# Layer-0 edges: GpSimd's row gathers kept at most four steps ahead instead of eight

## The chip, the cores and the metric

The kernel runs on one core of one Trainium2 chip. The metric is the device time of one execution in microseconds. Before the change it is 8455.34 us, the median of three executions (8423.16, 8455.34 and 8462.91).

## What is computed

Two layers of a graph network over 12500 nodes and 200000 edges. The part that matters is the message pass of layer 0:

```python
up0 = h0 @ W_up0;  up1 = einsum('ncx,cd->ndx', h1, W_up1)      # a table row of 4*64 floats for each node
r = silu(edge_rbf @ M1); r = silu(r @ M2); r = silu(r @ M3)    # for each edge
tpw = (r @ M4).reshape(-1, 4, C)
x0, x1 = up0[snd], up1[snd]                                    # rows gathered by source node
m0e = tpw[:, 0] * x0 * sh0 + tpw[:, 3] * einsum('ecx,ex->ec', x1, sh1) * inv3
m1e = tpw[:, 1] * x0 * sh1 + tpw[:, 2] * x1 * sh0
msg0 = segment_sum(m0e, rcv);  msg1 = segment_sum(m1e, rcv)    # edges are sorted by receiver
```

After it come linear maps, a polynomial and a normalisation, and then layer 1, two graph attention layers over the same edges.

## The kernel before, in words

The program is a series of stages. `head` writes the table of node rows to HBM; `layer0_edges` does the edges of layer 0; `stitch` and the later stages use what it wrote. The change touches `layer0_edges` alone, which in the profiled execution lasts from about 213 us to about 2837 us.

The edges are cut in tiles of 128. Four tiles are a step, eight steps are an iteration, and there are 49 iterations, so 392 steps and 1568 tiles (1563 of which have edges to gather for). The engines share the work so:

- GpSimd issues one indirect DMA for each tile (L585): 128 rows of 1 KB of the table, by the tile's source nodes, into the ring of row buffers `gb`. The ring has room for eight steps, 32 tiles. Before the four gathers of a step it waits on the semaphore `use`.
- TensorE makes the edge weights: one of the radial layers in most steps (L597, L602, into `pm`), then `paths` (L609, into `pt`), and it sums the messages of a step into `po` with a selection matrix (`sums`, L619).
- ScalarE does the SiLU of the radial layers (L661), builds the selection matrices (L666, L673), scales `pt` (L679) and evacuates `po` into `ost` (L685).
- VectorE makes the messages: in each step eight operations, L762 first, then L729 (the total of the step before), L766, L742 (the dot products of the next step, which is the first reader of that step's gathered rows), L769, L745, L774 and L749. L774 is the last to read the rows of its step; it raises `use` by one.
- SyncE stores `ost` to HBM (L545) and loads edge features (L536, L539).

VectorE, TensorE, ScalarE and SyncE run the 48 first iterations as a loop; GpSimd's are written out. All waits are on semaphores, of which TensorE raises three: `mm` after a radial layer, `pt` after `paths` and `sum` after `sums`. ScalarE waits for each of them, and through `pt` and ScalarE's scaling so does VectorE.

In the code `Signal.at(i, k)` is the value of a semaphore once step `k` (1 to 8) of iteration `i` has raised it, and `back=1` goes one iteration, eight steps, back. `s_use` starts with a base of eight, so that a wait for a step before the first is met from the beginning (the last of the eight is given once VectorE has cleared its buffers, at L720).

Of the kernel before, what the change touches and what calls it, by code (L numbers as in the profile page):

```python
# [81 lines left out]
def program(nc, a, out):  # L82
# [3 lines left out]
    with top:  # L86
# [52 lines left out]
        with ExitStack() as c:  # L139
            q.upper = sb(c, "upper", [P, P])  # L140
            q.lastpos = sb(c, "lastpos", [P, T])
            q.whole = sb(c, "whole", [P, T])
            q.node_id = sb(c, "node_id", [P, P], I32)
            q.cut_idx = sb(c, "cut_idx", [P, P], I32)
            q.cut_f = sb(c, "cut_f", [P, P])
            q.upto = sb(c, "upto", [P, P])
            q.src = sb(c, "src", [P, T], I32)
            head(nc, q)
            layer0_edges(nc, q)
            cleared(nc, q)  # L150
            stitch(nc, q)
# [318 lines left out]
def layer0_edges(nc, q):  # L470
# [5 lines left out]
    B = 4  # L476
    K = 2 * B
    BOTH = 3
    with ExitStack() as c:
        m1 = sb(c, "m1", [4 * R, 2 * HID])  # L480
        m23 = sb(c, "m23", [2 * HID, 2, 2 * HID])
# [28 lines left out]
        s_use = Signal(q.sem("use"), per=K, ahead=1)  # L510
# [18 lines left out]
        with nc.Block() as block:  # L529
# [48 lines left out]
            @block.gpsimd  # L578
            def _(eng):
                def body(i, last):  # L580
                    for k in range(1, K + 1):
                        eng.wait_ge(s_use.sem, s_use.at(i, k, back=1))
                        eng.nop(nofuse=True)
                        for j in range(filled(last, k)):
                            eng.indirect_dma_start(out=gb[:, group(k), half(k) + j, 0:4, :].rearrange("p a c -> p (a c)"), out_offset=None,  # L585
                                                   in_=q.table0[:, :],
                                                   in_offset=bass.IndirectOffsetOnAxis(ap=q.src[:, (i * K + k - 1) * 4 + j:(i * K + k - 1) * 4 + j + 1], axis=0)).then_inc(s_g[k - 1].sem, 16)
                for i in range(SB):
                    body(i, i == SB - 1)

            @block.tensor
            def _(eng):
# [19 lines left out]
                def sums(i, k):  # L612
# [3 lines left out]
                    for j in range(4):  # L616
                        parted = [msg[:, k % 4, j, :, :]] if j < BOTH else [msg[:, k % 4, j, :, :], tmp[:, k % 4, j, :, :]]
                        for y in parted:
# [93 lines left out]
            def _(eng):  # L712
# [12 lines left out]
                def total(i, k):  # L725

                    eng.wait_ge(s_use.sem, s_use.at(i, k))
                    m = msg[:, k % 4, 0:BOTH, :, :]
                    eng.tensor_tensor(m, m, tmp[:, k % 4, 0:BOTH, :, :], ALU.add).then_inc(s_msg.sem, 1)  # L729

# [1283 lines left out]
```

## Time and profile before

| what | value |
|---|---|
| median of the runs | 8455.34 us (8423.16 to 8462.91) |
| span of the profiled execution | 8387.7 us |
| VectorE busy in the span | 5313.3 us (63%) |
| GpSimd busy in the span | 5479.5 us (65%) |
| TensorE matmul busy | 2475.3 us (30%) |
| ScalarE busy | 2244.0 us (27%) |
| first and last gather of the stage | 213.2 and 2790.2 us |

The span runs from the first to the last instruction of the profiled execution. The profile has no further time for that execution; the median of the runs is 67.6 us above the span, which is what lies around it together with the spread of the runs. Shares over the whole span say little here, since the stages have different limits; the stage of the layer-0 edges is to be read by itself. A gather is an instruction of GpSimd, shown with the time GpSimd worked on it, and the transfer that it starts is in the rows of DMA. In a row, what stands in square brackets is how long the engine had been idle and what ended that.

### The profile page before, as it was taken

To read this page: it belongs to the slowest core of one execution; us is meant where nothing else is said; L and a number is where in the kernel's file an instruction comes from. 1 tells how busy PE (TensorE), PEld (TensorE's weight loads), DVE (VectorE), ACT (ScalarE), POOL (GpSimd) and SP (SyncE) were. 2 spreads that over 40 slices of the span, in tenths; PEclk is the share of its full clock that TensorE was granted. 3 is DMA by queue.
4 is the path that set the end of the run, shared out by engine and by line. 5 is a ranking of instruction groups with operands and counts; after the bars stand their busy time and mean duration, and the time that the engine had idled before them with its cause. 6 is when DMAs were issued, how large, how long until landed. Compare 5 with 4: busy or idle time off the path is not lost. (4 is left out here: it accounts for less than half of the span.)

```text
span 8387.7 us, 62428 instructions
## 1 busy us (share of the span) xinstructions
PE 2475.3 (30%) x11337; PEld 1696.4 (20%) x11337; DVE 5313.3 (63%) x9727; ACT 2244.0 (27%) x5114; POOL 5479.5 (65%) x5324
## 2 busy tenths in 40 slices
PE   5777677777777485000000000014000000000000
PEld 4444444444444264000000000003000000000000
DVE  6777788877777476465555555653355555565556
ACT  3666677766766352000000000002000000000002
POOL 4777677776777446666666666646666666666664
PEclk8888889988988698555555555557555555555555
DMA  7555555555555457565655555643555555555566
GB/s 236 160 162 163 155 170 169 171 164 160 169 168 164 121 151 204 172 192 184 189 179 187 181 186 181 189 153 93 151 186 185 181 184 184 186 185 187 182 191 219
DMA packets 791709, 1466.03 MB, mean 175 GB/s; under 512 B 188921, under 2 KB 522174, under 8 KB 791100
## 3 DMA queue, kind: packets, MB, share of 16 engines
q0 software_dynamic: 250192, 671.13, 29.9%
q1 hardware_dynamic: 541420, 793.88, 27.1%
q8 instruction: 28, 0.46, 0.0%
q14 instruction: 69, 0.57, 0.0%
HBM read 752.61 MB, written 713.36 MB: 175 GB/s over the span
## 5 line engine op out<-in xcount | busy, mean ns | idle before, releaser
L1821 POOL DMA_INDIRECT gb_g<-table,ix_g x3126 | 2962.1, 948 | 1567.2 <-issue 937.9
L585 POOL DMA_INDIRECT gb<-table,src x1563 | 1890.5, 1210 | 698.2 <-issue 472.9
L1927 DVE SCALAR_TENSOR_TENSOR gb_g<-gb_g,same_g,wv 128x256 f32<-128x256 f32 x3024 | 1448.4, 479 | 1278.1 <-DVE gb_g L1927 554.9
L1096 PE MATMUL pm<-ident,tl 128*4 128x128 f32 x2 | 0.7, 374 | 4655.1 <-DMA tl<-sums 4655.1
L619 PE MATMUL po<-parts,sel 128*128 128x256 f32 x3930 | 1034.6, 414 | 530.7 <-ACT ost L685 347.6
L1854 ACT ACTIVATE ww<-ee 128x132 f32<-128x132 f32 (+3 forms) x102 | 28.5, 280 | 4157.9 <-DVE ee L1905 2160.6
L1915 DVE TENSOR_TENSOR wv<-gb_g,ww 128x1024 f32<-128x1024 f32 x782 | 954.7, 1221 | 0.0
L1096 PEld LDWEIGHTS pm<-ident,tl 128*4 128x4 f32 x2 | 0.2, 81 | 4656.0 <-DMA tl<-sums 4656.0
L619 PEld LDWEIGHTS po<-parts,sel 128*128 128x128 f32 x3930 | 769.5, 204 | 778.4 <-issue 543.4
L762 DVE TENSOR_TENSOR pt<-gb,pt 128x256 f32<-128x256 f32 x392 | 164.6, 420 | 584.5 <-ACT pt L679 451.2
L679 ACT ACTIVATE pt<-pt,sh 128x128 f32<-128x128 f32 x1568 | 436.9, 345 | 344.4 <-remote 200.2
L666 ACT ACTIVATE sq<-iota_f,behind 128x128 f32<-128x128 f32 x1568 | 503.3, 413 | 0.0
L609 PE MATMUL pt<-m,r 64*128 64x256 f32 x3136 | 453.2, 407 | 122.3 <-DVE parts L774 96.8
L685 ACT ACTIVATE ost<-po 128x1024 f32<-128x1024 f32 x393 | 403.2, 1026 | 320.7 <-remote 226.7
L602 PE MATMUL pm<-r,m 128*128 128x512 f32 x784 | 387.7, 618 | 43.6 <-ACT r L661 25.8
L742 DVE TENSOR_TENSOR dots<-gb,sh 128x768 f32<-128x768 f32 x392 | 370.6, 945 | 33.4 <-DMA gb<-table,src 29.7
L729 DVE TENSOR_TENSOR parts<-parts 128x768 f32<-128x768 f32 x393 | 373.7, 951 | 0.0
L766 DVE TENSOR_TENSOR parts<-pt,sh 128x768 f32<-128x768 f32 x392 | 371.3, 947 | 0.0
L769 DVE TENSOR_TENSOR parts<-gb,pt 128x768 f32<-128x768 f32 x392 | 369.9, 944 | 0.0
L609 PEld LDWEIGHTS pt<-m,r 64*128 64x128 f32 x3136 | 285.0, 189 | 401.2 <-issue 386.4
L661 ACT ACTIVATE r<-pm 128x1024 f32<-128x1024 f32 x294 | 301.6, 1026 | 200.1 <-remote 94.0
L774 DVE TENSOR_TENSOR parts<-gb,pt 128x512 f32<-128x512 f32 x392 | 265.2, 677 | 0.0
(302 smaller groups left out, 4182.0 us busy)
## 6 DMA issues: line engine op xcount, KB each, us to landing
sums<-gb_g SPq DMA_DIRECT2D x780, 528.0 KB
sums<-ost SPq DMA_DIRECT2D x393, 512.0 KB
gb_g<-table,ix_g POOLq DMA_INDIRECT x3126
gb<-table,src POOLq DMA_INDIRECT x1563
table<-f SPq DMA_DIRECT2D x48, 520.0 KB
x<-in_x SPq DMA_DIRECT2D x50, 256.0 KB
at<-in_rbf SPq DMA_DIRECT2D x100, 128.0 KB
hT_d<-hT SPq DMA_DIRECT2D x49, 256.0 KB
```

Of the source, the lines that this page charges most:

```text
L585: eng.indirect_dma_start(out=gb[:, group(k), half(k) + j, 0:4, :].rearrange("p a c -> p (a c)"), out_offset=None, in_=q.table0[:, :], in_o ...
L602: ins = eng.matmul(pm[:, g, :], m23[:, n, :], r[n][:, g, :], start=True, stop=True)
L609: ins = eng.matmul(pt[k % 2][:, 2 * h + j, :], r3[hid(h), pair(k), group(k) % 2, j0:j0 + P], m4[hid(h), :], start=True, stop=True)
L619: ins = eng.matmul(po[:, j, :], sel[:, k % 4, j, :], y.rearrange("p a c -> p (a c)"), start=y is parted[0], stop=y is parted[-1])
L666: ins = eng.activation(sq[:, 4 * (k % 2) + j, :], q.iota_f[:, :], ACT.Square, scale=2.0, bias=behind2[:, bass.ds(i * (4 * K) + (4 * (k - 1 ...
L679: ins = eng.activation(w, w, ACT.Copy, scale=sh[:, group(k), 4 * ((k - 1) % 2) + j, 0:1])
L685: eng.activation(ost[:, k % 4, :, :], po[:, :, :], ACT.Copy).then_inc(s_ev.sem, 1)
L729: eng.tensor_tensor(m, m, tmp[:, k % 4, 0:BOTH, :, :], ALU.add).then_inc(s_msg.sem, 1)
L766: eng.tensor_tensor(msg[:, b, :, 1:4, :], bc(w[:, :, 1, :], 2, [P, 4, 3, C]), s1, ALU.mult)
L1821: eng.indirect_dma_start(out=gb[:, p, j, 0:FR], out_offset=None, in_=q.table1[:, :], in_offset=bass.IndirectOffsetOnAxis(ap=ix[:, p, j:j + ...
L1915: return eng.tensor_tensor(wv[k % 2][:, 0:n, :].rearrange("p t (h c) -> p t h c", c=C), f, bc(w, 3, [P, n, H, C]), ALU.mult)
L1927: ins = eng.scalar_tensor_tensor(rows[:, t0 + t, 0:D], row, same[:, t:t + 1], wv[k % 2][:, j, :], ALU.mult, ALU.add)
```

## The change

One constant and one wait. The wait before the four gathers of step `k` named the step eight steps earlier, `s_use.at(i, k, back=1)`; now it names the step four earlier, `s_use.at(i, k - AHEAD)` with `AHEAD = 4`. The ring `gb` keeps its size and its order. No instruction is added, removed or moved on any engine: only the value that GpSimd waits for is four higher.

```diff
     B = 4
     K = 2 * B
     BOTH = 3
+    AHEAD = 4
@@ gpsimd, body(i, last)
                     for k in range(1, K + 1):
-                        eng.wait_ge(s_use.sem, s_use.at(i, k, back=1))
+                        eng.wait_ge(s_use.sem, s_use.at(i, k - AHEAD))
                         eng.nop(nofuse=True)
                         for j in range(filled(last, k)):
                             eng.indirect_dma_start(out=gb[:, group(k), half(k) + j, 0:4, :].rearrange("p a c -> p (a c)"), out_offset=None,
```

## Rows read from the trace of the kernel before

**Rows 1.** Costliest groups (busy, mean; idle before), and line L585's durations and ends.
```profile
L585 POOL DMA_INDIRECT gb<-table,src x1563 | 1890.5, 1210 | 698.2 <-issue 472.9
...
L585 POOL DMA_INDIRECT gb<-table,src x1563: 942/947/1788, 213.2 to 2790.2; - x196
```

**Rows 2.** Waits in the stage: who waited for whom, total us, times, longest.
```profile
POOL gb L585 <- issue: 472.9, 1538, 1.7
DVE pt L762 <- ACT pt L679: 451.2, 40, 35.7
...
POOL gb L585 <- DVE parts L774: 215.0, 24, 12.8
...
DVE dots L742 <- DMA gb<-table,src: 29.7, 15, 2.8
```

**Rows 3.** Timeline of an undisturbed step: start, duration, engine, line.
```profile
957.51 0.42 DVE L762 TENSOR_TENSOR pt<-gb,pt 128x256 f32<-128x256 f32 x1
...
957.83 1.78 POOL L585 DMA_INDIRECT gb<-table,src  x1 [0.30 <-issue]
...
959.92 1.42 POOL L585 DMA_INDIRECT gb<-table,src  x1 [0.30 <-issue]
...
961.65 0.95 POOL L585 DMA_INDIRECT gb<-table,src  x1 [0.30 <-issue]
...
962.58 0.42 DVE L762 TENSOR_TENSOR pt<-gb,pt 128x256 f32<-128x256 f32 x1
```

**Rows 4.** Windows of L585 alone: gathers in three stretches.
```profile
264.00:390.00 126.00, 98.25 (x73) 0.97 0.62 186
412.00:447.00 35.00, 21.73 (x23) 0.60 0.38 109
452.00:598.00 146.00, 110.31 (x85) 0.97 0.59 178
```

**Rows 5.** Windows of L762 alone: VectorE's steps in such stretches.
```profile
264.00:390.00 126.00, 10.47 (x25) 0.97 0.62 186
...
452.00:598.00 146.00, 10.96 (x27) 0.97 0.59 178
2795.00:2840.00 45.00, 2.96 (x7) 0.96 0.35 118
```

**Rows 6.** Timeline of a shortage and the standstill that follows it.
```profile
987.42 0.96 DVE L742 TENSOR_TENSOR dots<-gb,sh 128x768 f32<-128x768 f32 x1 [2.43 <-DMA gb<-table,src]
...
1000.98 1.88 PE L602 MATMUL pm<-r,m 128*128 128x512 f32 x4
...
1034.65 1.02 ACT L661 ACTIVATE r<-pm 128x1024 f32<-128x1024 f32 x1 [9.40 <-remote]
1035.20 0.95 POOL L585 DMA_INDIRECT gb<-table,src  x1 [0.30 <-issue]
...
1041.75 1.11 ACT L679 ACTIVATE pt<-pt,sh 128x128 f32<-128x128 f32 x4 [6.08 <-PE pt L609]
...
1042.90 0.43 DVE L762 TENSOR_TENSOR pt<-gb,pt 128x256 f32<-128x256 f32 x1 [34.15 <-ACT pt L679]
...
1048.46 1.61 POOL L585 DMA_INDIRECT gb<-table,src  x1 [12.31 <-DVE parts L774]
```

**Rows 7.** Windows of all engines: a standstill, and undisturbed steps.
```profile
412.00:446.00 34.00, 9.50 (x22) 5.34 (x22) 0.00 (x0) 2.57 (x5) 21.73 (x23) 0.61 0.39 112
956.00:976.00 20.00, 18.10 (x84) 11.67 (x84) 20.00 (x33) 17.74 (x44) 16.34 (x13) 1.00 0.62 188
```

**Rows 8.** Timeline: the stage's first step, and a shorter standstill between two of GpSimd's waits.
```profile
246.48 0.43 DVE L762 TENSOR_TENSOR pt<-gb,pt 128x256 f32<-128x256 f32 x1 [21.22 <-issue]
...
452.19 1.61 POOL L585 DMA_INDIRECT gb<-table,src  x1 [11.58 <-DVE parts L774]
...
483.89 0.43 DVE L762 TENSOR_TENSOR pt<-gb,pt 128x256 f32<-128x256 f32 x1 [10.82 <-ACT pt L679]
...
489.46 1.61 POOL L585 DMA_INDIRECT gb<-table,src  x1 [10.20 <-DVE parts L774]
```

## The prediction

> **What bounds the stage now.** I read the costliest groups first, then the waits within 210 to 2850 us, then the timeline of single steps, and last windows that count gathers and steps. The stage is a contest between two engines. VectorE's undisturbed step takes 5.07 us, from 957.51 to 962.58 [rows 3], and VectorE is then busy without a gap (20.00 of 20 us [rows 7]). So 392 steps would take 1987 us. The stage takes some 2590 us from its first step at 246.48 [rows 8] to the end near 2837. The missing 600 us are VectorE's idle time.
>
> GpSimd explains it. A gather takes it 0.95 us plus 0.30 us between two, 1.25 us, when VectorE is idle; beside a busy VectorE some take 1.42 and 1.78 us [rows 1, 3]. In an undisturbed step it therefore issues three gathers, and a step eats four. Counted over long stretches: 73 gathers in 25 steps, 85 in 27 steps [rows 4, 5], about 3 to 3.15 a step. The lead of the gathers over VectorE thus falls by about a quarter step in each step: from eight full steps it falls to seven in the first step (GpSimd starts only when that step has raised `use`), and 21 steps later it is under two. Then VectorE waits for a gather, 2.43 us at 985 us [rows 6]; there are 15 such waits, 29.7 us in all [rows 2], so the shortage itself is cheap.
>
> What follows is not. One to three steps after each shortage (14 times, the first at 390 us, then every 22 to 32 steps) everything but GpSimd stands still for 25 to 45 us. TensorE's radial layer at 1000.98 ends by 1002.9, but ScalarE, which waits for nothing else, starts on it at 1034.65; the next of its signals arrives at 1041.75, and VectorE restarts at 1042.90 after 34.15 us of idleness [rows 6]. In such a stretch VectorE does nothing and GpSimd issues 23 gathers at the fast rate [rows 4, 7]. GpSimd's last gather is at 1035.20, which fills the ring; then, and only then, do TensorE's signals come through. In all of some 16 standstills VectorE restarts 3 to 7 us after GpSimd's last gather. So I read it as: while GpSimd issues gathers back to back with VectorE idle, TensorE's semaphore signals reach the others 10 to 25 us late, and the state feeds on itself until GpSimd is stopped by its own wait. The waits show the same from the other side: VectorE idle 451.2 us for ScalarE's scaling, in 40 waits, and GpSimd idle 215.0 us for `use`, in 24 [rows 2]. Sixteen of those 24 are long, 9 to 13 us; the others are short ones with a full ring.
>
> GpSimd is therefore the engine that sets the stage's length. Its account from 213.2 us to the end of its last gather, 2791.6 us [rows 1]: 1563 gathers at 0.947 = 1480 us; 473 us between them; 410 us of stretching beside VectorE (1890.5 - 1480); 215 us of waiting for `use` [rows 1, 2]; sum 2578 us. After its last gather VectorE still does the seven last steps, about 45 us [rows 5].
>
> **The change, part by part.** No instruction comes or goes, and none is moved, so no queue is passed. The wait that GpSimd makes before each step is met four steps later.
>
> (a) The two first terms, 1480 and 473 us, stay.
>
> (b) The waits. After a standstill the lead is four steps, not eight. It falls to three in the first step and then by a quarter each: 3.00, 2.75, 2.50, 2.25, 2.00, 1.75, so the shortage comes in the 7th step instead of the 23rd. Add the one to three steps until the standstill and the cycle has about 9 steps where it has about 25 to 27 now. A standstill also comes without a shortage: at 473 us, four steps after a restart, with the ring nearly full, VectorE was idle 10.82 us [rows 8]. Of 14 cycles six or seven had one of at least 6 us within the first eight steps. With such an interruption in 45 of 100 cycles there are 1.45 standstills in 9 + 2 = 11 to 13 steps, one in about 8. Without any there would be 392/9 = 43, with them 392/8 = 49. I take 47. Each ends as now: GpSimd full, 3 to 7 us until TensorE's signals are through, and then a whole step of VectorE until `use` rises. That is a wait of 12.31, 11.58 or, after the shorter standstill, 10.20 us [rows 6, 8], on average 11.4. What is queued behind it on GpSimd is only more gathers, which VectorE needs 3 steps later; nobody else waits for them. 47 x 11.4 = 536 us against 215: +321 us.
>
> (c) The stretching. A step that VectorE does while GpSimd waits stretches no gather. 410 us over about 360 steps is 1.14 us a step; 23 more such steps give -26 us.
>
> (d) The tail. VectorE has three or four steps left after the last gather, not seven: 4 x 5.07 = -20 us. The start: GpSimd now stops after 16 gathers, at 213.2 + 16 x 1.25 = 233 us, so that the first standstills (21.22 us before the first step [rows 8] and 12 us after it) shrink; but this shows on VectorE, not in GpSimd's account, where it is the first of the 47 waits. I count nothing.
>
> The sum is 321 - 26 - 20 = +275 us, on the span 8387.7 -> 8663, all of it in this stage. The median lies 67.6 us above the span, so the forecast is 8455 + 275 = 8730 us. Each standstill gets shorter, 8 to 9 gathers (10 us) plus 5 us instead of 25 to 45, but VectorE's idle total grows, since GpSimd's work is fixed and its waits are added to it.
>
> The bounds of (b). Below: the shorter standstill may let TensorE's signals through at once when GpSimd stops, so that a wait is one step plus 2 us, 7 us: 47 x 7 = 329, the sum +68, or 8525. Above: the state may return as soon as after 20 us of uninterrupted gathers (GpSimd resumed at 452.19, VectorE stopped at 473 [rows 8]), a cycle of 5.6 steps, 70 waits: 798 - 215 - 52 - 20 = +511, or 8965.
>
> **A rule of the Trainium skill.** Beside VectorE's two-input operations the gathers took 1.42 and 1.78 us instead of 0.95 [rows 3], and the lead drains by that. The Trainium skill ("SBUF — State Buffer", Who interferes with whom) infers the contrary: `tensor_tensor` takes only the read side of the pair it shares with GpSimd, so descriptor generation is not held up. By it four gathers would take 4 x 1.25 = 5.0 us of a 5.07 us step, the lead would never drain, and the change would do nothing, 8455 us. The measurement differs, and it decides. The same section says that TensorE and ScalarE never wait on anyone, by which the lateness of TensorE's signals would not be GpSimd's doing; no row shows what path the signals take.
>
> **The rivals.**
> - *No standstills, faster.* If the state needs a long uninterrupted run of gathers, stopping GpSimd early prevents it, at startup first and then after every refill. The lead would then hover near two steps, each with a short shortage as at 985 us [rows 6]. GpSimd's account: no waits (-215), stretching in nearly all steps (+30), tail -20: about -200 against the profile, 8255; with some standstills left, 8300. It decides if an uninterrupted run under about 20 us never leads to one. Against it: after every one of the 14 shortages the standstill came within three steps, and shortages will come.
> - *Same.* The lead above four steps is a reserve that never pays, and waits added in one place are saved in another. For it: the shortage comes anyway. Against it: GpSimd's account is full, and any added wait in it ends up in the time. 8455.
> - *Shorter waits.* The lower bound of (b), 8525.
> - *Standstills crowd.* The upper bound of (b), 8965.
> - *Fixed length.* The standstill is not ended by GpSimd's stop but lasts 30 us or more whatever GpSimd does; then 43 of them cost 43 x 34 = 1460 us of idleness against 600, 9300 us. Against it: the one at 473 us lasted 10.82 us and ended, like the others, just after the ring was full.
>
> **How the numbers follow.** The forecast has 0.62 (8640 to 8820), crowding 0.12, shorter waits 0.10, no standstills 0.08, same 0.05, fixed length 0.03. The range 8520 to 8940 takes in the forecast, nearly all of the shorter waits and half of the crowding, about 0.78. A difference of under 0.5%, 42 us, can't be told from none in this kernel. Faster: 0.09, mostly the first rival. Within 0.5%: 0.06. Slower: 0.85.
>
> **What the changed profile would show.** GpSimd's waits for `use` 40 to 60 instead of 24, 450 to 650 us in total, still 10 to 12 us each; VectorE's waits for the gathered rows about 40 instead of 15; VectorE's idle stretches of 12 to 20 us instead of 25 to 45, one every 7 to 9 steps; gathers in undisturbed steps still 0.95, 1.42 and 1.78 us; everything after the stage unchanged but later. The prediction is wrong if GpSimd's waits sum to under 300 us, if undisturbed stretches are longer than 15 steps, or if the standstills last on after GpSimd has stopped.

## The result, and the profile after

The changed kernel takes 8522.95 us, the median of four executions (8491.58 to 8534.22), beside 8444.53 us before on the same chip (8423.16 to 8462.91). The ratio is 1.011, with a 95% interval of 1.0084 to 1.0136. It is slower, as forecast, but by 78 us where 275 were forecast (8730 us, with a range of 8520 to 8940). In the profiled execution the span is 8532.5 us, 144.8 us above that of before. Line numbers of the stage are one higher than before: L586 is the gather, L763 the first operation of a step, L775 the one that raises `use`.

The costliest group of the stage and its line, as in [rows 1]:

```profile
L586 POOL DMA_INDIRECT gb<-table,src x1563 | 1769.9, 1132 | 990.6 <-DVE parts L775 504.9 <-issue 473.4 <-DVEq L714 12.3
...
L586 POOL DMA_INDIRECT gb<-table,src x1563: 943/949/1783, 217.5 to 2964.7; - x196
```

The waits between 210 and 3000 us, as in [rows 2]:

```profile
DVE pt L763 <- ACT pt L680: 587.2, 89, 15.2
POOL gb L586 <- DVE parts L775: 504.9, 68, 11.9
POOL gb L586 <- issue: 473.4, 1494, 9.5
...
DVE dots L743 <- DMA gb<-table,src: 56.2, 30, 3.7
```

GpSimd waits 504.9 us for `use` where it waited 215.0, and VectorE's waits for ScalarE's scaling have gone from 40, the longest 35.7 us, to 89, the longest 15.2 us. Between gathers lie 473.4 us as before. But the busy time of the gathers has fallen from 1890.5 to 1769.9 us. GpSimd's account, in the terms of the prediction, from the first gather to the end of the last (us):

| term | before | after | difference | forecast | the repeat (again4) |
|---|---|---|---|---|---|
| 1563 gathers at 0.947 | 1480 | 1480 | 0 | 0 | 1480 |
| between gathers | 473 | 473 | 0 | 0 | 465 |
| waiting for `use` (b) | 215 | 505 | +290 | +321 | 411 |
| stretching beside VectorE (c) | 410 | 290 | -120 | -26 | 301 |
| sum | 2578 | 2748 | +170 | +295 | 2656 |
| from the last gather's end to the stage's end (d) | 45 | 18 | -27 | -20 | 17 |

With a start 4 us later the stage ends 146.5 us later, at 2983.3 instead of 2836.8 us, and that is the span's difference but for 1.7 us. From VectorE's side, between its first step and the stage's end: it was idle 110 us more before L763, 29 us more before L743, where it waits for rows, and busy 10 us more.

The forecast's cycle is there. One of them, from the timeline (start, duration, engine, line; in brackets the idle time before and what ended it):

```profile
612.83 0.43 DVE L763 TENSOR_TENSOR pt<-gb,pt 128x256 f32<-128x256 f32 x1
613.16 1.78 POOL L586 DMA_INDIRECT gb<-table,src  x1 [0.30 <-issue]
...
617.40 0.96 DVE L743 TENSOR_TENSOR dots<-gb,sh 128x768 f32<-128x768 f32 x1 [2.42 <-DMA gb<-table,src]
617.74 1.44 POOL L586 DMA_INDIRECT gb<-table,src  x1 [0.30 <-issue]
619.48 0.95 POOL L586 DMA_INDIRECT gb<-table,src  x1 [0.30 <-issue]
...
620.41 0.42 DVE L763 TENSOR_TENSOR pt<-gb,pt 128x256 f32<-128x256 f32 x1
620.74 0.95 POOL L586 DMA_INDIRECT gb<-table,src  x1 [0.30 <-issue]
...
623.24 1.22 POOL L586 DMA_INDIRECT gb<-table,src  x1 [0.30 <-issue]
...
628.52 1.04 POOL L586 DMA_INDIRECT gb<-table,src  x1 [0.30 <-issue]
629.87 0.95 POOL L586 DMA_INDIRECT gb<-table,src  x1 [0.30 <-issue]
...
633.22 1.02 ACT L662 ACTIVATE r<-pm 128x1024 f32<-128x1024 f32 x1 [6.14 <-remote]
...
639.89 0.95 POOL L586 DMA_INDIRECT gb<-table,src  x1 [0.30 <-issue]
643.86 1.12 ACT L680 ACTIVATE pt<-pt,sh 128x128 f32<-128x128 f32 x4 [9.62 <-remote]
645.01 0.43 DVE L763 TENSOR_TENSOR pt<-gb,pt 128x256 f32<-128x256 f32 x1 [14.14 <-ACT pt L680]
```

A shortage of 2.42 us, two steps later a standstill of 14.14 us, during which GpSimd issues until the cap stops it, and a restart 4 us after its last gather: [rows 6] in small. One thing is new to the eye: up to the shortage the gathers take 1.78 us and the like, as in [rows 3]; after it, with VectorE as busy as before, they take 0.95, 1.22 and 1.04 us. The windows over the same 126 us as [rows 4, 5] show what that does:

```profile
264.00:390.00 126.00, 83.16 (x73) 0.85 0.51 154
```
```profile
264.00:390.00 126.00, 7.65 (x18) 0.85 0.51 154
```

The first is L586, the second L763. GpSimd has issued 73 gathers, exactly as many as before, in 83.16 us of work instead of 98.25; VectorE has made 18 steps instead of 25.

### The profile page after: what moved, and what is told of

Its sections match the earlier page's. It is cut to its first block and busy times, and to the rows that moved or that the text cites. A ratio compares the mean times of both kernels' runs of the same rounds, so it can differ in the third digit from the quotient of the medians.

```text
span 8532.5 us, 62428 instructions
## 1 busy us (share of the span) xinstructions
PE 2570.0 (30%) x11337; PEld 1758.5 (21%) x11337; DVE 5325.1 (62%) x9727; ACT 2241.3 (26%) x5114; POOL 5375.9 (63%) x5324
## 5 line engine op out<-in xcount | busy, mean ns | idle before, releaser
L586 POOL DMA_INDIRECT gb<-table,src x1563 | 1769.9, 1132 | 990.6 <-DVE parts L775 504.9
L620 PE MATMUL po<-parts,sel 128*128 128x256 f32 x3930 | 1110.1, 437 | 613.7 <-ACT ost L686 428.7
L620 PEld LDWEIGHTS po<-parts,sel 128*128 128x128 f32 x3930 | 821.9, 218 | 882.7 <-issue 639.4
L763 DVE TENSOR_TENSOR pt<-gb,pt 128x256 f32<-128x256 f32 x392 | 166.8, 426 | 688.0 <-ACT pt L680 587.2
L743 DVE TENSOR_TENSOR dots<-gb,sh 128x768 f32<-128x768 f32 x392 | 372.2, 949 | 62.0 <-DMA gb<-table,src 56.2
L730 DVE TENSOR_TENSOR parts<-parts 128x768 f32<-128x768 f32 x393 | 377.2, 960 | 0.0
L775 DVE TENSOR_TENSOR parts<-gb,pt 128x512 f32<-128x512 f32 x392 | 266.8, 681 | 0.0
```

The lines of the kernel that those rows point to most:

```text
L620: ins = eng.matmul(po[:, j, :], sel[:, k % 4, j, :], y.rearrange("p a c -> p (a c)"), start=y is parted[0], stop=y is parted[-1])
```

## The experiments

All ratios are to the kernel before, run on the same chip beside the changed one, with 95% intervals. The median of the kernel before was 8393.63 us beside ahead6, ahead3, order8 and order4; 8410.67 beside the kernels with "beside" or "half" and a cap in their names; 8382.94 beside again4, oldp4, besidep4 and besidep2; 8384.76 beside oldp2, oldp4cap4 and oldp4cap3. Every count from a trace rests on one execution.

### How the time depends on the cap: ahead6, ahead3, and the change again

```diff
-    AHEAD = 4
+    AHEAD = 6        # ahead6; 3 in ahead3; again4 is the change itself
```

> The kernel after with AHEAD = 6 (24 tiles). Theory A (GpSimd's account): the cap costs through the number of waits of GpSimd for `use`, which grows as the drain from the cap to under two steps gets shorter (22 steps at a cap of eight, 14 at six, 6 at four). Then six lies between: waits of 300 to 360 us in all against 215 and 505, gather stretching between 290 and 410 us, time 8455 to 8490, that is 0.1 to 0.6% over before. Theory B (only the two ends differ by chance, the cap does not matter): within 0.3% of before, with no order in the three. Both: the standstills last as long as it takes to issue the gathers from two steps to six (16 x 1.25 = 20 us) plus 5 us, about 25 us at most, if the cap ends them.

> The kernel after with AHEAD = 3 (12 tiles). Theory A: the drain from three steps takes 2 steps, a shortage or a standstill comes every 4 to 6 steps, GpSimd's waits for `use` rise to 90 or more and 650 to 800 us in all; gather stretching falls below 290 us, to about 200. Time 8560 to 8700, 1.4 to 3% over before. Theory B: within 0.3% of before. If the standstills are ended by the cap, none lasts over 12 us (4 gathers and 5 us, with a shortage in it).

> The kernel after, once more. Its ratio to before should be 1.008 to 1.014, and its trace should give the same account: waits for `use` 450 to 550 us, stretching 260 to 320 us, against 215 and 410 before. If the account differs by more than 50 us in a term, single traces do not carry the comparison.

ahead6: 8418.34 us, 1.003 (1.0015 to 1.0045). ahead3: 8350.05 us, 0.9948 (0.9932 to 0.9964), faster than before. again4: 8451.06 us, 1.0093 (1.0074 to 1.0112). ahead6 had 294.2 us of waits for `use` and 365 us of stretching, between the caps of eight and four. The repeat's ratio came as expected, its waits (410.5 us, expected 450 to 550) did not: they are 94 us from those of the first profile. By its own expectation a term of one trace is then not exact enough to compare; the stretching, 290 and 301 us in the two, is. The time rises from a cap of eight to four and falls at three, which a model of "a lower cap, more waits" can't give. The waits of ahead3:

```profile
POOL gb L586 <- DVE parts L775: 250.6, 81, 16.7
...
DVE dots L743 <- DMA gb<-table,src: 224.0, 147, 4.1
```

With three steps of lead at most, VectorE waits for its rows 147 times, never over 4.1 us, and has only 18 idle stretches over 4 us (107 us in all; before 26 with 520 us, after 57 with 591 us). The expectation of a slower kernel missed (1.4 to 3% over before was expected, 0.5% under it was measured): I had taken the standstills to follow from shortages, and here there are five times the shortages of after and a third of the standstills.

### What stretches a gather: order8 and order4

Each gather's duration against VectorE's timeline gave a rule: a gather that starts while a VectorE operation with two inputs in SBUF runs (L729, L742, L745, L749) takes until that operation ends, with any such one that follows without a gap, plus 0.82 us. It gives the 1.78, 1.42 and 0.95 us of [rows 3], and it gives 427 of the 431 gathers of before that start inside such an operation, to 0.06 us; the 271 that take 1.78 us start within 0.02 us before one. The next kernels put such operations elsewhere in the step (order8 with a cap of eight, order4 of four).

```diff
+                        if ahead:
+                            dot_products(i + up, j, last).then_inc(dv.sem, 1)
...
-                            dot_products(i + up, j, last).then_inc(dv.sem, 1)
-                        eng.tensor_tensor(tmp[:, b, :, 1:4, :], x1, bc(w[:, :, 2, :], 2, [P, 4, 3, C]), ALU.mult)
-                        if ahead:
...
+                        eng.tensor_tensor(tmp[:, b, :, 1:4, :], x1, bc(w[:, :, 2, :], 2, [P, 4, 3, C]), ALU.mult)
```

> The kernel before (cap of eight steps), but VectorE's eight operations of a step stand in another order: L762, L729, L742, L766, L745, L769, L774, L749 (the dot products of the next step one place earlier, the first addition of dots one place earlier). Same work. Theory C (a gather that starts while a VectorE operation with two SBUF inputs runs, L729, L742, L745, L749, lasts until that one has ended and 0.82 us more; in the old order GpSimd locks into starts at 0.32, 2.41 and 4.14 us of the step, three gathers a step; in this order starts 1.25 us apart fall beside those operations): four gathers a step, no drain, no shortage, so nearly no standstills and VectorE busy without a gap; stage of 392 x 5.1 = 2000 us plus 30 at its start, time 8445 - 560 = 7880, at most 8050. Rival D (stretching comes from VectorE's or the memory's load as such, whatever the order): three gathers a step as before, 8445 +- 40. Rival E (standstills are TensorE's own, not due to a shortage of rows): four gathers a step but still standstills of 10 us and more, every 8 steps or so; 8200 or more.

> The kernel after (cap of four steps) with VectorE's order as in the run before this one. Theory C: the lead never drains, so the cap never bites beyond keeping GpSimd in step: the same time as with a cap of eight, 7880, within 0.5% of it. Rival D: 8523 as the kernel after. Theory F (the early stop of GpSimd by itself costs time, by the short waits for `use` and the slower restart): some 0.5 to 1% slower than the same order with a cap of eight.

order8: 8375.12 us, 0.998 (0.9963 to 0.9996). order4: 8444.32 us, 1.0056 (1.0036 to 1.0076). The expected time (about 7880 us) was far off, since the total (L730) and the dot products (L743) now stand side by side. From order8's timeline:

```profile
347.85 0.95 DVE L730 TENSOR_TENSOR parts<-parts 128x768 f32<-128x768 f32 x1
348.22 2.26 POOL L586 DMA_INDIRECT gb<-table,src  x1 [0.30 <-issue]
348.72 0.95 DVE L743 TENSOR_TENSOR dots<-gb,sh 128x768 f32<-128x768 f32 x1
...
350.79 0.95 POOL L586 DMA_INDIRECT gb<-table,src  x1 [0.30 <-issue]
352.04 0.94 POOL L586 DMA_INDIRECT gb<-table,src  x1 [0.30 <-issue]
...
353.29 2.27 POOL L586 DMA_INDIRECT gb<-table,src  x1 [0.30 <-issue]
```

The gather that starts at 348.22 waits for both: 348.72 + 0.95 + 0.82 = 350.49, measured 350.48. But this second half of the rule doesn't always hold: of the 303 gathers of order8 that start inside L730, 228 last until L743 has ended, and 75 only until 0.8 us past the end of L730. The three gathers with their gaps, 2.26 + 0.95 + 0.94 + 0.90, are one VectorE step of 5.07 us, so the phase repeats itself step after step: three a step again. Such a lock holds where the sum of three fits the step; GpSimd stays in that phase until something shifts it. In this order too the cap of four costs some 0.8% (1.0056/0.998), with GpSimd's waits at 489.3 us against 281.5.

### Gathers that are not stretched: beside8 and beside4

L774 moves forward to the place right behind L729, and L766 and L769 stand one such place later each: L762, L729, L774, L742, L766, L745, L769, L749. The two-input operations touch neither here nor in the order before; what changes is the time between them, by which, with the rule, gathers 1.25 us apart fall beside them (`use` is raised by the last reader, now L769).

```diff
-                        eng.wait_ge(dv.sem, dv.at(i, n + 1))
-                        eng.tensor_tensor(msg[:, b, :, 1:4, :], bc(w[:, :, 1, :], 2, [P, 4, 3, C]), s1, ALU.mult)
+                        eng.wait_ge(dv.sem, dv.at(i, n))
+                        eng.tensor_tensor(both, rows[:, :, 0::4, :], w[:, :, 0::3, :], ALU.mult)
...
-                        eng.tensor_tensor(both, rows[:, :, 0::4, :], w[:, :, 0::3, :], ALU.mult).then_inc(s_use.sem, 1)
+                        eng.tensor_tensor(tmp[:, b, :, 1:4, :], x1, bc(w[:, :, 2, :], 2, [P, 4, 3, C]), ALU.mult).then_inc(s_use.sem, 1)
```

> Cap of eight steps; VectorE's order in a step is L762, L729, L774, L742, L766, L745, L769, L749, and `use` is raised by L769, the last reader of the rows. Same work. Theory C, corrected by the run order8 (there L729 and L742 stood side by side, and a gather that started in the first lasted until both had ended, 2.27 us): a gather that starts while an operation with two SBUF inputs runs lasts until that operation and any such one that follows it without a gap have ended, and 0.82 us more. Worked out with that rule, the order before gives 3.0 gathers a step (measured 3), order8 gives 3.0 (measured 3), and this one 3.98, since each start 1.25 us after the last falls outside the four operations. So: no gathers of 1.4 us and more in undisturbed steps, no drain, shortages under 5. Theory A (standstills come from shortages) then gives 8393 - 500 = 7890, at most 8000. Theory G (standstills also come at a full lead, as the ones of 5 to 12 us at a lead of 7 in order8, whenever GpSimd issues at 1.25 us): shortages vanish, but VectorE is still idle 100 to 400 us for ScalarE's scaling; 8000 to 8300. Rival D (the order does not matter): 8393.

> VectorE's order as in beside8, cap of four steps. Theory A: without a drain the cap is never felt, the same time as beside8 within 0.5%. Theory G: GpSimd's stop ends each standstill earlier, after 4 to 5 gathers instead of as many as the ring has free; if the standstills of beside8 are short ones near the full ring, both are equal, otherwise the cap of four is faster by up to 200 us.

beside8: 8677.36 us, 1.0325 (1.0283 to 1.0366). beside4: 8680.21 us, 1.0304 (1.0272 to 1.0337). Both are slower than any time expected. The waits of beside8:

```profile
POOL gb L586 <- DVE parts L775: 837.7, 320, 11.3
DVE pt L763 <- ACT pt L680: 681.3, 119, 11.8
```

The stretching did go, from 410 to 136 us, and with it nearly all shortages, and the kernel became 3% slower. VectorE's idle stretches of over 4 us went from 26 to 78 (713 us in all). So shortages don't cause the standstills. The cap makes no difference here (83 stretches, 732 us in beside4). A standstill of beside8, from its timeline:

```profile
821.83 0.95 POOL L586 DMA_INDIRECT gb<-table,src  x1 [0.30 <-issue]
...
825.19 2.42 PE L620 MATMUL po<-parts,sel 128*128 128x256 f32 x10
...
826.90 1.28 ACT L667 ACTIVATE sq<-iota_f,behind 128x128 f32<-128x128 f32 x4
...
831.94 0.96 DVE L775 TENSOR_TENSOR parts<-gb,pt 128x768 f32<-128x768 f32 x1
...
836.11 1.02 ACT L686 ACTIVATE ost<-po 128x1024 f32<-128x1024 f32 x1 [7.92 <-remote]
...
838.22 0.95 POOL L586 DMA_INDIRECT gb<-table,src  x1 [0.30 <-issue]
841.75 1.02 ACT L662 ACTIVATE r<-pm 128x1024 f32<-128x1024 f32 x1 [4.62 <-remote]
...
843.82 0.43 DVE L763 TENSOR_TENSOR pt<-gb,pt 128x256 f32<-128x256 f32 x1 [10.58 <-ACT pt L680]
```

TensorE's sums end at 827.61; ScalarE, free from 828.19 on, starts on them at 836.11, 7.92 us later, while VectorE works on to 833. Fourteen gathers, 1.25 us apart but for a few hundredths, run without a pause from 821.83 to 839.17; the signal is that given during the fifth. VectorE restarts 4.65 us after the last of them.

The traces also hold the times at which semaphores were updated, and they show where the lateness lies. In the standstill of [rows 6] the radial layer's matmul ends at 1002.86 us, the update of its semaphore stands at 1034.63, and ScalarE starts at 1034.65. In the traces of before and of beside8 every recorded update by ScalarE or VectorE stands within 0.013 us of the end of the instruction that made it; only TensorE's are late. So the receiver isn't slow: the update comes late. As the ends of matmuls are modelled in a profile, it stays open whether the matmul's completion is late or the message of it.

I then set each signal of TensorE against the number of gathers that GpSimd had issued without a pause and unstretched (each under 1.15 us, gaps under 0.35 us) at the matmul's end. Counted are signals whose own update is on record (787 of 1059 in before; the others have no record of their own). "Late" is over 1 us; each cell has late of counted:

| gathers so far | before | after | beside8 | oldp2 (below) |
|---|---|---|---|---|
| 0 (stretched, or GpSimd waits) | 20 of 564 (4%) | 33 of 481 (7%) | 60 of 439 (14%) | 0 of 413 |
| 1 or 2 | 12 of 138 (9%) | 36 of 188 (19%) | 47 of 148 (32%) | 0 of 120 |
| 3 or 4 | 7 of 19 (37%) | 26 of 51 (51%) | 51 of 93 (55%) | 0 of 77 |
| 5 or 6 | 25 of 27 (93%) | 60 of 64 (94%) | 114 of 114 | 0 of 35 |
| 7 and more | 37 of 39 (95%) | 67 of 69 (97%) | 90 of 98 (92%) | 0 of 103 |

In half8 (below) none of 902 signals with no such gathers before them was late. In oldp2 the runs are counted across its pauses.

By itself that is a correlation. The kernels with pauses below test it.

### A cap without a refill: half8 and half4

These two kernels leave out half of the work of GpSimd: from the second iteration on they gather two of a step's four tiles, and the other two keep older rows, so that the output is wrong. VectorE, TensorE, ScalarE and SyncE do all of theirs.

```diff
-                        for j in range(filled(last, k)):
+                        for j in range(min(filled(last, k), 4 if i == 0 else 2)):
...
-                        eng.wait_ge(s_g[k - 1].sem, s_g[k - 1].at(i, n))
+                        eng.wait_ge(s_g[k - 1].sem, s_g[k - 1].at(i, min(n, 2)))
```

> The kernel before, cap of eight, but from the second iteration on GpSimd gathers only two of a step's four tiles (the other two keep older rows, so those messages are computed from wrong rows); VectorE, TensorE, ScalarE and SyncE do all their work. Theory A: GpSimd has 2 x 1.25 to 2 x 1.7 us to do in a step of 5.07, no drain, no shortage, no standstills: stage 392 x 5.07 = 1987 us and 30, GpSimd waits 600 us or more for `use` in some 390 waits, time 8393 - 560 = 7830 to 7880. Theory E (the standstills are TensorE's, ScalarE's or the stores' own): VectorE's idle time for L762 stays over 300 us, 8150 or more.

> The kernel after, cap of four, with only two of a step's four tiles gathered from the second iteration on, as in half8. Theory A: equal to half8 within 0.3%, since the cap costs only where the lead has to be refilled. Theory F (a lead of four steps is too short by itself, because of the landing time of the transfers or the wait that GpSimd makes in each step): 50 us or more over half8.

7820.87 and 7816.56 us, one execution each. The cap makes no difference, and after a first idle stretch of 9.7 us near 260 us, while all four tiles were still gathered, there is no standstill. From half8's windows (busy us and count of PE, PEld, DVE, ACT, POOL; granted clock), and from the same stretch of before:

```profile
400.00:2000.00 1600.00, 1457.35 (x6636) 947.06 (x6636) 1600.00 (x2528) 1421.60 (x3397) 953.28 (x632) 1.00 0.53 163
```
```profile
400.00:2000.00 1600.00, 1152.80 (x4937) 744.73 (x4938) 1200.52 (x1890) 1055.61 (x2527) 1160.95 (x965) 0.87 0.54 162
```

VectorE is busy for all of the 1600 us. GpSimd waits for `use` 379 times, 664.2 us in all, which costs nothing when the lead has nothing to win back.

### A pause for GpSimd: oldp4, besidep4, besidep2, oldp2, oldp4cap4, oldp4cap3

GpSimd clears an unused buffer (a memset of 128x512) after each fourth gather; in oldp2 after each second; besidep4 and besidep2 have the order of beside8, besidep2 with a memset of half the size after each second. oldp4cap4 and oldp4cap3 are oldp4 with a cap of four and three. Before each memset GpSimd also waits for its own last one.

```diff
+        idle = sb(c, "idle", [P, 512])
...
+                            if j % 4 == 4 - 1:
+                                if own.n:
+                                    eng.wait_ge(own.sem, own.n)
+                                own.up(eng.memset(idle[:, :], 0.0))
```

> The kernel before (cap eight, VectorE's old order), and GpSimd writes a scratch tile of 128x512 (about 0.5 us) after each step's four gathers. Theory H, from the traces so far (a signal of TensorE is late only when GpSimd has issued four or more gathers 1.25 us apart without a pause; it is prompt when the last gather was stretched or waited): runs of unstretched gathers are cut at four, so standstills over 10 us fall from 20 to under 5 and VectorE's idle time is mostly shortages of 1 to 3 us. GpSimd's account is 1480 + 473 + about 235 for the writes + 410 or less of stretching + waits under 80 = 2600 to 2680; time 8410 +- 60, since the writes cost what the waits gave. Rival I (any work of GpSimd counts, or the mean rate of gathers): the standstills remain, 20 of them, and the writes come on top: 8550 to 8650.

> beside8 (VectorE's new order, gathers unstretched) with the write of 128x512 after each step's four gathers. Theory H: standstills nearly vanish (they were 78 of over 4 us in beside8), GpSimd needs 4 x 1.25 + 0.55 = 5.6 us a step, so the stage takes 392 x 5.6 = 2195 us plus some stretching of 130, ending near 2570; time 8410 - 270 = 8140, at most 8300. Rival I: standstills remain at 50 or more and the time is 8650 or more.

> beside8 with a write of 128x256 (about 0.3 us) after every second gather. Theory H with a short pause sufficing: at most two gathers in a run, standstills gone, 2 x (2.5 + 0.35) = 5.7 us a step, 8160 to 8250. If a pause must be of 0.5 us or more: standstills remain, 8500 or more. Rival I: 8650 or more.

> The kernel before with the write of 128x512 after every second gather, cap eight. Theory H: standstills are fewer than in oldp4, under 15 of over 4 us, but the writes cost 784 x 0.55 = 430 us of GpSimd's time, 215 more than in oldp4, of which the stretching gives back 50 to 100: 0.99 to 1.01 of before. If the pause was not what helped, the standstills stay as many as in oldp4 and the time is 1.01 or more.

> oldp4 (VectorE's old order, the write of 128x512 after each four gathers) with a cap of four steps instead of eight. Theory H (the cap costs by the waits at the end of each standstill, and the pause has cut the standstills; so in oldp4 GpSimd waited for `use` only 68 us): the cap of four changes little, waits 60 to 150 us, time within 0.5% of oldp4, 0.978 to 0.988 of before. Theory F (a lead of four steps costs by itself, in every step): about 1% over oldp4, 0.993 of before, as between the kernels before and after.

> The same with a cap of three steps. Theory H: what standstills are left (27 of over 4 us in oldp4, 213 us in all) are ended after four gathers, against which the lead, which hovers near two steps in any case, is hardly touched: 0.975 to 0.985 of before. Theory F: 0.99 or more.

| kernel | cap | us | ratio (95%) | VectorE idle over 4 us | GpSimd waits for `use`, us |
|---|---|---|---|---|---|
| before (profile) | 8 | 8387.7 span | 1 | 520 us, 26 times | 215.0 |
| oldp4 | 8 | 8255.29 | 0.983 (0.9806 to 0.9855) | 213, 27 | 67.6 |
| oldp4cap4 | 4 | 8236.74 | 0.9829 (0.9805 to 0.9853) | 84, 12 | 63.5 |
| oldp4cap3 | 3 | 8227.73 | 0.9814 (0.9792 to 0.9837) | 18, 4 | 71.4 |
| oldp2 | 8 | 8252.88 | 0.9855 (0.9833 to 0.9876) | none | none |
| besidep4 | 8 | 8325.34 | 0.9935 (0.9911 to 0.9959) | 324, 43 | 266.2 |
| besidep2 | 8 | 8381.45 | 1.0 (0.9984 to 1.0015) | 345, 51 | 293.0 |

The added work makes the kernel faster, oldp4 and oldp2 by more than was expected (8410 us with 60 either way, and 0.99 to 1.01). From oldp4, the memset's line, and a stretch with it (the gather is L588 there):

```profile
L594 POOL MEMSET idle<- x390: 538/543/551, 218.4 to 2672.6; 128x512 f32 x195
```
```profile
1002.16 1.78 POOL L588 DMA_INDIRECT gb<-table,src  x1 [0.30 <-issue]
1004.24 1.43 POOL L588 DMA_INDIRECT gb<-table,src  x1 [0.30 <-issue]
1005.66 0.55 POOL L594 MEMSET idle<- 128x512 f32 x1
1006.37 0.95 POOL L588 DMA_INDIRECT gb<-table,src  x1 [0.16 <-issue]
```

The memset isn't stretched: 871 of those of 128x512 in oldp4, oldp2 and besidep4 start while a two-input operation of VectorE runs, and none took over 0.56 us. From the waits of oldp2 (L749 is the dot products there):

```profile
DVE dots L749 <- DMA gb<-table,src: 436.3, 309, 3.3
...
POOL gb L588 <- issue: 366.3, 1561, 0.3
```

With a pause after every second gather GpSimd never again waits for `use`, and VectorE has 309 shortages, none over 3.3 us, and not one standstill. In the order of beside8 the same memset takes 3.8% off (0.9935/1.0325). Its expected times (besidep4 8140 us and at most 8300, besidep2 8160 to 8250) missed: standstills remain, 43 and 51. In the table above 51 of 93 signals are late at three or four gathers already, which would account for them; that is argued, not tested.

Under the pause the cap costs nothing: eight, four and three give 0.983, 0.9829 and 0.9814, intervals that overlap. Without it they gave 1, 1.0093 and 0.9948. So a lead of four steps has no price of its own here; the cap costs where signals come late and the lead has to be won back after a standstill. How that price splits on VectorE varies: in the first profile of the changed kernel its idle stretches of over 4 us sum to 591 us against 520 before, in the repeat to 464, while its shorter ones grew in both. oldp4cap3, at 8227.73 us, has the lowest median of all kernels with a right output, 1.9% under before.

## Why the prediction was right and wrong

- **The sign and the main mechanism held.** The first cycle is where it was put: the first step at 244.41 us, the lead 4.00, 3.00, 2.75 and so on to 1.75 at the seventh step (274.81 us), a shortage of 3.3 us at 277, and a standstill of 14.0 us at 293.6 that ended with the cap. No standstill lasted over 15.2 us where before they lasted to 35.7; 45 of the 57 ended 1.8 to 6.3 us after GpSimd's last gather. Of the other twelve, 4.9 to 9.9 us long, eight ended while it was still issuing and four at about the end of its last gather. So the stop isn't their only end, as I had read it, and the trace of before shows that already: 8 of its 26 idle stretches of over 4 us ended while GpSimd issued on, the one up to 849.57 us after 26.92 us. "Fixed length", "no standstills" and "same" are ruled out. That 8522.95 us still lies within the stated range is luck: the low end of the range stood for shorter waits, and most of what brought the profiled time below the forecast was the stretching.
- **(b), the waits: +290 of +321 in the first profile, +195 in the repeat.** The product of 47 waits and 11.4 us came out near the total by two errors that cancel in part: 68 waits of 7.4 us on average (504.9/68), namely 51 of 4 us or more (469 us, 9.2 on average) and 17 short ones. Standstills also came without a shortage, a few steps after a restart, about 10 us long with five gathers (before 1546.83 and 1577.54 us, for instance), and such a one costs GpSimd less, 9.1 us. The repeat, 72 waits and 410.5 us, shows that this term moves by nearly 100 us from one execution to the next, which a single sum didn't allow for; there the term is 126 us short of the forecast.
- **(c), the stretching: -120 and not -26; this is the step that failed.** It is 94 us below the forecast in the first profile and 83 in the repeat, the one term that missed by much in both. I took 1.14 us of stretching for each step, and only the steps made while GpSimd waits as spared. But the stretching isn't a price per step. It belongs to a phase, 1.78, 1.42 and 0.95 us, in which GpSimd is locked to VectorE's step (order8 shows the lock at another place, with 2.26 us). Each shortage and each restart breaks it, and with 57 idle stretches instead of 26 more steps are made out of lock. In the same 126 us the stretching is 98.25 - 73 x 0.947 = 29 us before, in 25 steps [rows 4, 5], and 14 us after, in 18: 1.17 and 0.78 us a step. Over the stage, the steps that hold just the three gathers of 1.78, 1.42 and 0.95 us number 259 of 391 before, 98 after and 104 in the repeat, with 1.31 us of stretching each; the other undisturbed steps have 0.75 to 0.79 us. The repeat gives -110. (In ahead3 there is not one such step.)
- **(d), the tail: -27 of -20**, right.
- **The time around the span** was misread. I put the median's 67.6 us above the span down to it and to the spread; the changed kernel's profiled execution took 8534.22 us with a span of 8532.5, so 1.7 us lie outside, and the trace of before was of an execution that was 0.8% quicker than the median shown with it. It didn't enter the difference, but by it the profiled difference, +144.8, and that of the medians, +78, can't agree: executions of the changed kernel differ by 43 to 53 us among themselves. The repeat's profile has +49, its medians +68.
- **The cause of the standstill** was half right. TensorE's signals do come late while GpSimd issues without a pause, and its stop ends most of the standstills. That VectorE must be idle for it, and that a shortage starts it, was wrong: at 828 us in beside8 VectorE was busy and nothing was short. The shortage matters since it breaks the lock, after which gathers run unstretched, and it is in runs of three and more of these that TensorE's signals are late (the table above). So the stretching, in the prediction a pure cost, also protects: with a third of it (beside8) the kernel is 3.2% slower.
- **The rule of the Trainium skill** ("SBUF — State Buffer", Who interferes with whom), that `tensor_tensor` does not hold up descriptor generation, does not hold for these gathers, by the durations above. But each of them also reads its 128 source nodes from SBUF (`src`), and the same section has two-input operations contend with a GpSimd instruction that reads SBUF, and not with one that only writes it. Both halves agree with the traces: gathers stretched to 1.78 us, memsets never over 0.56 us. The prediction weighed only the first rule. Which of a gather's accesses is held up, no run separates. That TensorE and ScalarE never wait on anyone agrees for ScalarE (its evacuation took 1.03 us on average before and after); whether TensorE's matmuls waited, or only their signals, no run shows.

What stays open: by which path a run of gathers delays TensorE's signals, and whether it is the matmul's completion or its message that is held up. No experiment here separates the descriptors' writes from the gathered rows' transfers, since both follow from each gather. Nor is it shown that the pause works by its length and not by what a memset does, or by the lower rate of gathers that it brings. And the trace of before is a single one, so that each difference of terms carries its spread.

## What to carry to other kernels

When an engine that runs ahead is capped, ask what is won and lost each time it is stopped and restarted, and look first whether it falls behind by itself: a cap cost nothing here wherever the lead didn't have to be won back. A stretch in which several engines wait for something that has already ended may be a late signal; see what another engine is doing without a pause at that time, and try a short pause there. A stretched instruction isn't a price per step but a phase that may lock, so undoing it can't be priced by an average.

## What was not expected of the hardware

- GpSimd's indirect DMA of 128 rows takes 0.947 us and 0.30 us to the next. Started beside a VectorE operation with two SBUF inputs, it lasts until 0.82 us past the end of that operation (1.42 or 1.78 us), and where another follows at once often past the end of that one (2.26 us, in 228 of 303 cases of order8). The lock to a step of 5.07 us follows. A memset on GpSimd isn't stretched by such operations.
- Of TensorE's semaphore updates that came at the fifth gather of such a run or later, 1.25 us apart, 94% were over 1 us late in the trace of before (62 of 66), 95% in after and 96% in beside8; at the fifth or sixth the late ones were late by 16, 10 and 10 us on average. Updates by ScalarE and VectorE never were (before and beside8). A memset of 0.54 us after every fourth gather makes the kernel 1.7% faster, and one after every second leaves no late signal and no standstill at all.
